# First norm's rows written at the end of the preceding pass, second norm's rows ahead of the rescaled residual, in a graph-attention and mixture-of-experts block

## The chip, the cores and the metric

One core of a Trainium2 chip runs the whole program. The metric is the device time of one execution in microseconds. The median of three runs of the kernel before is 1715.24 us (1714.30 to 1721.26).

## The reference

The input is x (128 graphs, 128 nodes, 128 features) and a boolean adjacency of 128x128x128. Cut to what is computed:

```
xn  = layernorm(x);  h = xn W^T, 4 heads of 32
e   = leaky_relu(a_src + a_dst^T, 0.2), masked by adj; alpha = softmax(e)
x1  = x + alpha h                                     # graph attention
z   = layernorm(x1)                                   # input of the block below, and its residual
hN  = rmsnorm(z, ln1);  q,k,v (4 query, 2 key heads), rope, causal softmax, y
x2  = z + y wo^T
f   = rmsnorm(x2, ln2);  router: softmax over 8 experts, the best two, weights normalized
out = x1 + x2 + sum over the two experts of weight * ((silu(f w1) * (f w3)) w2)    # inner width 341
```

## The kernel before, in words

All arithmetic is float32 except masks and small 0/1 matrices. Four graphs form a group; there are 32 groups. A software pipeline runs over passes, and the work of one pass is named by a stage, a part and sometimes an index:

- G: graph attention of group g. G.xn writes the normalized rows (VectorE), transposes them (TensorE) and copies them out (ScalarE); G.h projects; G.p1.j are the masked scores of graph j, with their maximum on VectorE and exp on ScalarE; G.o1.j transposes the probabilities, G.v1.j multiplies by the values; G.ot transposes back, scales, and GpSimd adds x (x1).
- A: causal attention of group a = g-1. A.hN writes and transposes the normalized rows; A.q, A.k, A.kk, A.v the projections, rope and their transposes; A.s2.j, A.o2.j, A.v2.j the four graphs; A.rb expands the reciprocal sums.
- T: group t = g-2. T.yT and T.wo give x2; T.ms (GpSimd) takes the mean squares that ScalarE left and writes the reciprocal root and the base of the output; T.f is the third norm; T.lg the router; T.rank the place of each token in its expert's list (slot); T.sc.i, i of 0..7, scatter the token rows into `routed`, one indirect DMA each; T.tab picks the next eight tiles.
- E: the eight expert tiles of wave w = g-4. E.l.r loads a tile of 128 rows, E.x.r transposes it, E.u.r does w1 and w3 (VectorE calls the second product g), E.t.r transposes the gated rows, E.d.r multiplies by w2, E.s.r scatter-adds to `out` (indirect DMA). F is the same for what the wave of the pass ahead left over: tiles 6 and 7.
- N.nx: loads, statistics and mask of group g+1. M.na: mean and variance of the group's x1, for A of the pass after.

Each engine has its own list of these steps, written out by hand in three tables: `FILLING` (lines 55 to 73, passes 0 to 5), `ORDER` (lines 75 to 93, passes 6 to 30), `DRAINING` (lines 95 on, pass 31 and after). `phase1` walks a table; a step whose stage isn't active in a pass is skipped. Engines meet only at semaphores: a step waits at its head, and what stands behind it in its engine's list waits with it.

What the steps around the change wait for: POOL's M.na (lines 414 to 417) waits for VectorE's statistics and writes the reciprocal roots `rr`; VectorE's A.hN waits for `rr` and writes, graph by graph, hN (line 703) and z (line 705), eight instructions; TensorE's A.hN waits for all of them. VectorE's G.xn (line 691) is the first step of a pass, four instructions. TensorE's T.wo is behind T.yT; TensorE's E.t.r and F.t.r wait for ys of the tile ahead (line 927, VectorE's step d), since both use one PSUM bank. POOL's scatter-adds are a chain: E.s.r waits until the DMA of the one ahead has landed (`zs`), and a tile's load on SP waits until the scatter-add eight tiles back has landed. POOL's T.sc.0 waits for `slot`. A wave's first load waits for the table and for the scatters T.sc of all groups that it can hold. SP's N.nx waits until the group ahead's x1 is there. In pass 2, ScalarE's T.rank scales w1 and w3 by ln2 (lines 591 and 592).

Of the kernel before, what the change touches and what calls it, by code (L numbers as in the profile page):

```python
# [33 lines left out]
GB = 4  # L34
# [22 lines left out]
        F.x.7 F.t.6 F.u.7 G.xn F.d.6 T.yT G.h A.hN G.p1.0 F.t.7 A.q E.x.0 T.wo E.u.0 G.p1.1 F.d.7 G.o1.0 E.x.1 A.k E.t.0 E.u.1 G.p1.2 E.d.0  # L57
        E.x.2 A.s2.0 E.t.1 E.u.2 T.f E.d.1 G.v1.0 T.lg E.x.3 G.o1.1 E.u.3 E.t.2 A.s2.1 T.rank G.v1.1 A.o2.0 E.d.2 E.x.4 G.p1.3 E.u.4 G.o1.2
        A.v2.0 E.t.3 E.x.5 G.v1.2 A.s2.2 E.d.3 A.o2.1 E.u.5 E.t.4 G.o1.3 A.s2.3 A.v2.1 G.v1.3 A.o2.2 E.x.6 G.ot E.d.4 E.u.6 A.v2.2 E.t.5
        A.o2.3 E.d.5 A.v2.3""".split(),  # L60
    "dve": """
        G.xn A.hN F.u.7 F.d.6 F.g.7 N.nx T.yT G.p1.0 A.q E.u.0 T.wo E.g.0 F.d.7 G.p1.1 E.u.1 A.kk E.g.1 E.d.0 T.f A.s2.0 G.p1.2 E.u.2 E.d.1
        E.g.2 T.lg E.u.3 A.s2.1 E.g.3 T.rank E.d.2 E.u.4 G.p1.3 E.g.4 A.s2.2 E.d.3 T.tab E.u.5 A.s2.3 E.g.5 G.ot E.d.4 A.rb E.u.6 E.g.6 M.na
# [13 lines left out]
        F.x.7 T.yT G.xn F.u.7 G.h F.t.6 A.hN G.p1.0 F.d.6 A.q E.x.0 T.wo F.t.7 E.u.0 G.o1.0 F.d.7 E.x.1 G.p1.1 E.u.1 E.t.0 A.k G.v1.0 E.d.0  # L77
# [1093 lines left out]
```

## Time and profile before

| | |
|---|---|
| median of three runs | 1715.24 us |
| the profiled execution | 1715.57 us |
| its span on the engines | 1713.8 us |
| granted TensorE clock, mean | 0.974 of full speed |
| busy: TensorE, VectorE, ScalarE, GpSimd | 1510.0, 1353.1, 1104.8, 946.2 us |
| indirect scatter-adds to `out` | 264, 1584 ns each on GpSimd's queue |
| indirect scatters to `routed` | 256, 1029 ns each |

In the tables of rows below PE is TensorE's matmul, PEld its weight load, DVE VectorE, ACT ScalarE, POOL GpSimd; L and a number is a line of the kernel. A row of a timeline has the start and the length in us, the engine, the line, the operation with its output and inputs, a count, and in brackets how long the engine sat idle before it and what ended that.

### The profile page before, as it was taken

The numbers are of one execution on the slowest core, as the hardware profiler recorded it, in microseconds if no ns is written. First come the engines' busy times: TensorE is split into PE (matmuls) and PEld (weight loads), VectorE is DVE, ScalarE is ACT, GpSimd is POOL, SyncE is SP. The second block draws the span as 40 slices with busy tenths as digits, with TensorE's granted clock in tenths as the row PEclk, the third lists the DMA queues.
The fourth block names the chain that finished last, engine by engine and source line by source line (L and its number), as shares of the span: only waits on it lengthen the run. The fifth ranks groups of instructions, "written<-read, shape, count | busy, mean of one in ns | idle before, by whom it ended". The sixth has DMA issues, their size and how long they took to land. (4 is left out here: it accounts for less than half of the span.)

```text
span 1713.8 us, 40681 instructions
## 1 busy us (share of the span) xinstructions
PE 1510.0 (88%) x10930; PEld 1130.0 (66%) x10930; DVE 1353.1 (79%) x4333; ACT 1104.8 (64%) x4356; POOL 946.2 (55%) x848
## 2 busy tenths in 40 slices
...
DMA packets 141737, 79.08 MB, mean 46 GB/s; under 512 B 31909, under 2 KB 137165, under 8 KB 141261
## 3 DMA queue, kind: packets, MB, share of 16 engines
...
q14 instruction: 122, 1.00, 0.2%
q10 hardware_dynamic: 960, 0.20, 0.1%
...
## 5 line engine op out<-in xcount | busy, mean ns | idle before, releaser
L460 POOL DMA_INDIRECT out<-ys,xt x264 | 418.3, 1584 | 501.7 <-DMA out<-ys,xt 360.1
L444 POOL DMA_INDIRECT routed<-fx,slot x256 | 263.5, 1029 | 130.4 <-issue 71.3
L1128 PEld LDWEIGHTS bank<-w_s,hsT 128*128 128x128 f32 (+1 forms) x1584 | 203.9, 192 | 49.5 <-issue 43.8
L1128 PE MATMUL bank<-w_s,hsT 128*128 (+1 forms) x1584 | 226.5, 279 | 8.6 <-ACT hsT L613 7.8
L1107 PE MATMUL bank<-w_s,xT 128*128 x528 | 205.4, 471 | 21.7 <-ACT xT L606 20.4
L549 ACT ACTIVATE p<-ub,nm 128x128 f32<-128x128 f32 x512 | 198.5, 391 | 33.5 <-DVE nm L769 32.7
L909 DVE SCALAR_TENSOR_TENSOR hg<-sg,bank 128x341 f32<-128x341 f32 x264 | 133.8, 507 | 84.8 <-ACT sg L600 83.3
L1111 PE MATMUL bank<-w_s,xT 128*128 x528 | 196.3, 454 | 0.0
L560 ACT ACTIVATE p<-bank,nm 128x128 f32<-128x128 f32 x512 | 180.0, 371 | 1.7 <-DVE nm L775 1.5
L600 ACT ACTIVATE sg<-bank 128x341 f32<-128x341 f32 x264 | 119.8, 454 | 94.1 <-PE bank L1107 92.1
L948 PE MATMUL bank<-ident,p 128*128 128x128 f32 x1024 | 156.8, 276 | 18.5 <-ACT yU L586 9.3
L606 ACT ACTIVATE xT<-bank 128x128 f32<-128x128 f32 x264 | 73.6, 279 | 149.3 <-PE bank L1094 148.2
L948 PEld LDWEIGHTS bank<-ident,p 128*128 128x128 f32 x1024 | 119.8, 141 | 62.4 <-issue 26.4
L1121 PE MATMUL bank<-ident,hu 128*128 128x128 f32 (+1 forms) x792 | 135.1, 280 | 28.8 <-DVE ys L927 19.5
L1022 PEld LDWEIGHTS bank<-xnT,wd 128*128 128x128 f32 x1024 | 138.4, 196 | 10.5 <-issue 5.9
L917 DVE TENSOR_TENSOR hu<-bank,hg 128x341 f32<-128x341 f32 x264 | 134.5, 509 | 12.1
L1022 PE MATMUL bank<-xnT,wd 128*128 128x128 f32 x1024 | 138.3, 279 | 0.0
L1121 PEld LDWEIGHTS bank<-ident,hu 128*128 128x128 f32 (+1 forms) x792 | 95.5, 146 | 64.8 <-DVE hu L917 35.5
L612 ACT ACTIVATE hsT<-bank 128x256 f32<-128x256 f32 x264 | 101.7, 385 | 55.4 <-PE bank L1121 54.6
L1111 PEld LDWEIGHTS bank<-w_s,xT 128*128 128x128 f32 x528 | 101.3, 192 | 51.9 <-issue 1.6
L1034 PE MATMUL bank<-kbd,qT 128*128 128x512 f32 x256 | 130.7, 592 | 0.0
L757 DVE TENSOR_TENSOR tb<-bank,hE 128x512 f32<-128x512 f32 x128 | 88.4, 690 | 49.8 <-PE bank L1022 46.5
...
## 6 DMA issues: line engine op xcount, KB each, us to landing
xt<-routed SPq DMA_DIRECT2D x264, 65.0 KB, 1.9
...
out<-ys,xt POOLq DMA_INDIRECT x264
routed<-fx,slot POOLq DMA_INDIRECT x256
...
```

The lines of the kernel that those rows point to most:

```text
L444: pool.indirect_dma_start(routed, bass.IndirectOffsetOnAxis(slot[p][:, i:i + 1], 0), fx[i // GB][p][:, i % GB, :], None).then_inc(S[f"sc{p ...
L460: pool.indirect_dma_start(out_rows, bass.IndirectOffsetOnAxis(xt[r][:, C:C + 1].bitcast(I32), 0), ys[r][:], None, compute_op=ALU.add, **bo ...
L549: last = act.activation(p1[j % 2][:, h, :], ub[j % 2][:, h, :], ACT.Exp, bias=nm1[:, j, h:h + 1], accum_out=sum1[:, j, h:h + 1])
L560: last = act.activation(p2[j % 2][:, h, :], a0[:, h * L:(h + 1) * L], ACT.Exp, bias=nm2[:, j, h:h + 1], accum_out=sum2[:, j, h:h + 1])
L909: dve.scalar_tensor_tensor(out=hg[r % 2][:], in0=sg[r % 2][:], scalar=1.0, in1=h1_p[:, 0:HID], op0=ALU.add, op1=ALU.mult).then_inc(S["hg"], 1)
L917: dve.tensor_tensor(hu[r % 2][:], h3_p[:, 0:HID], hg[r % 2][:], ALU.mult).then_inc(S["hu"], 1)
L948: last = pe.transpose(ps[:, j * 128:(j + 1) * 128], src[:, j, 0:128], ident[:])
L1022: last = pe.matmul(ps[:, h * L:(h + 1) * L], wd[:, h, :], xnT[:, j, :], start=False, stop=h == NH - 1)
L1107: pe.matmul(h1_p[:, 0:HID], xT[q][:], w1_s[:, bass.ds(e, 1), :].rearrange("c a n -> c (a n)"), start=True, stop=True).then_inc(S["h1"], 1)
L1111: pe.matmul(h3_p[:, 0:HID], xT[q][:], w3_s[:, bass.ds(e, 1), :].rearrange("c a n -> c (a n)"), start=True, stop=True).then_inc(S["h3"], 1)
L1121: last = pe.transpose(hs_p[0:n, c * 128:(c + 1) * 128], hu[r % 2][:, o:o + n], ident[:])
L1128: last = pe.matmul(y_p[:, 0:C], hsT[r % 2][0:n, c, :], w2_s[0:n, bass.ds(e, 1), c, :].rearrange("p a c -> p (a c)"), start=c == 0, stop=c ...
```

## The change

- VectorE's G.xn becomes N.xn: it writes the rows of group g+1, and stands near the end of pass g (for the first group, ahead of the loop).
- A.hN writes the four hN alone. z becomes a step A.z with a semaphore of its own, `z`; VectorE's T.wo and M.na and POOL's M.na and G.ot wait for it where they waited for hN or for nothing.
- All three tables are written anew. Besides the two moved steps, few neighbours change places in `ORDER`; `FILLING` and `DRAINING` change more.

```diff
@@ ORDER (after; the lines of before are in the listing above)
 "pe":   F.x.7 T.yT G.xn F.u.7 G.h A.hN F.t.6 G.p1.0 F.d.6 A.q E.x.0 F.t.7 T.wo E.u.0 G.o1.0 F.d.7 E.x.1 G.p1.1 E.u.1 E.t.0 A.k G.v1.0 E.d.0
         E.x.2 G.p1.2 T.f E.u.2 E.t.1 A.s2.0 E.d.1 E.x.3 T.lg G.o1.1 E.t.2 E.u.3 A.o2.0 E.d.2 A.s2.1 T.rank G.v1.1 A.v2.0 E.x.4 G.o1.2 E.u.4
         G.p1.3 G.v1.2 E.t.3 E.x.5 A.s2.2 E.d.3 A.o2.1 E.u.5 E.t.4 G.o1.3 A.s2.3 A.v2.1 G.v1.3 A.o2.2 G.ot E.x.6 E.d.4 A.v2.2 E.t.5 E.u.6
         A.o2.3 E.d.5 A.v2.3
 "dve":  A.hN T.yT A.z F.u.7 F.g.7 G.p1.0 F.d.6 A.q E.u.0 T.wo E.g.0 F.d.7 G.p1.1 E.u.1 T.f A.kk E.d.0 E.g.1 G.p1.2 E.u.2 A.s2.0 E.d.1 E.g.2
         T.lg E.u.3 E.d.2 A.s2.1 E.g.3 T.rank E.u.4 E.g.4 G.p1.3 A.s2.2 N.nx E.d.3 T.tab A.s2.3 E.u.5 G.ot E.g.5 E.d.4 A.rb M.na E.u.6 N.xn
         E.d.5 E.g.6
 "pool": F.s.6 T.ms F.s.7 E.s.0 E.s.1 E.s.2 T.sc.0 T.sc.1 T.sc.2 N.nx E.s.3 T.sc.3 T.sc.4 G.ot T.sc.5 T.sc.6 M.na T.sc.7 E.s.4 E.s.5
 "sp":   F.l.7 E.l.0 N.nx E.l.1 E.l.2 E.l.3 E.l.4 E.l.5 T.f E.l.6
@@ FILLING (after, cut)
 "pe":   G.xn T.yT F.x.7 F.t.6 G.h F.u.7 F.d.6 G.p1.0 A.hN F.t.7 T.wo A.q E.x.0
...
 "dve":  N.nx A.hN T.yT F.u.7 F.g.7 F.d.6 G.p1.0 T.wo A.q
...
         T.lg E.u.3 A.s2.1 E.g.3 E.d.2 T.rank E.u.4 G.p1.3 E.g.4 A.s2.2 E.d.3 T.tab A.s2.3 E.u.5 G.ot E.g.5 E.d.4 A.z N.xn M.na A.rb E.u.6
...
 "act":  ... G.p1.3 A.s2.2 A.o2.1 G.o1.3 E.u.5 T.rank E.t.4 G.v1.3 A.v2.1 A.s2.3 A.o2.2 E.x.6 A.v2.2 A.o2.3 E.t.5 E.u.6 A.v2.3
@@ DRAINING (after, cut)
 "dve":  A.hN T.yT F.u.7 F.d.6 F.g.7 G.p1.0 A.z A.q T.wo E.u.0
...
 "pool": T.ms F.s.6 F.s.7 E.s.0 E.s.1 T.sc.0 T.sc.1 T.sc.2 T.sc.3 T.sc.4 T.sc.5 T.sc.6 T.sc.7 E.s.2 G.ot E.s.3 M.na E.s.4 E.s.5 N.nx
 "sp":   F.l.7 E.l.0 E.l.1 E.l.2 E.l.3 E.l.4 E.l.5 E.l.6 N.nx T.f
@@ code
-                def xn_():
-                    dve.wait_ge(S["rstd"], g + 1)
+                def xn_():
+                    n, q = g + 1, 1 - p
+                    dve.wait_ge(S["rstd"], n + 1)
...
-                        dve.tensor_scalar(xn[:, j, :], xs[p][:, j, :], mv_g[:, j, 0:1], rstd[:, j:j + 1],
+                        dve.tensor_scalar(xn[:, j, :], xs[q][:, j, :], mv_g[:, j, 0:1], rstd[:, j:j + 1],
...
                 def hN_():
                     dve.wait_ge(S["norm_a"], a + 1)
                     if late(a, 1):
                         dve.wait_ge(S["hT_ps"], a)
-                    if late(a, 2):
-                        dve.wait_ge(S["x2"], a - 1)
                     for j in range(GB):
-                        dve.tensor_scalar(hN[:, j, :], x1[pa][:, j, :], mv_a[:, j, 0:1], rr[:, 1, j:j + 1],
-                                          ALU.subtract, ALU.mult)
-                        dve.tensor_scalar(z[pa][:, j, :], ..., ALU.subtract, ALU.mult).then_inc(S["hN"], 1)
+                        dve.tensor_scalar(hN[:, j, :], x1[pa][:, j, :], mv_a[:, j, 0:1], rr[:, 1, j:j + 1],
+                                          ALU.subtract, ALU.mult).then_inc(S["hN"], 1)
+                def z_():
+                    dve.wait_ge(S["norm_a"], a + 1)
+                    if late(a, 2):
+                        dve.wait_ge(S["x2"], a - 1)
+                    for j in range(GB):
+                        dve.tensor_scalar(z[pa][:, j, :], ..., ALU.subtract, ALU.mult).then_inc(S["z"], 1)
...
+                    dve.wait_ge(S["z"], 4 * t + 4)                 # in wo_
...
             begin()
+            steps(-1, 1)["xn"]()
```

## Rows read from the trace of the kernel before

**Rows 1.** Busy time and granted clock in passes 6 to 30 (window 262 to 1456).
```profile
262.00:1456.00 1194.00, 1129.04 (x8453) 856.66 (x8453) 1046.77 (x3351) 847.15 (x3376) 731.65 (x653) 1.00 0.26 47
```
**Rows 2.** Waits of TensorE in passes 6 to 29: total us, times, longest.
```profile
PE bank L948 <- DVE xn L691: 19.6, 24, 0.9
PE bank L1121 <- DVE ys L927: 15.4, 31, 1.5
PE bank L948 <- DVE z L705: 11.3, 24, 1.3
PE bank L1107 <- ACT xT L606: 3.2, 21, 0.2
```
**Rows 3.** Timeline of TensorE, start of pass 16.
```profile
739.21 0.66 PE L948 MATMUL bank<-ident,xn 128*128 128x128 f32 x4 [0.86 <-DVE xn L691]
...
742.69 0.66 PE L948 MATMUL bank<-ident,hN 128*128 128x128 f32 x4 [0.44 <-DVE z L705]
743.18 0.38 PE L1019 MATMUL bank<-mask,identb 128*128 128x512 bf16 x1
...
746.80 1.06 PE L979 MATMUL bank<-wo_s,yT 128*128 128x128 f32 x8
747.69 0.49 PE L1121 MATMUL bank<-ident,hu 128*128 128x128 f32 x3
748.02 0.78 PE L1107 MATMUL bank<-w_s,xT 128*128 x2
```
**Rows 4.** Timeline of VectorE, end of pass 15 and start of pass 16.
```profile
720.16 0.50 DVE L909 SCALAR_TENSOR_TENSOR hg<-sg,bank 128x341 f32<-128x341 f32 x1
720.76 0.52 DVE L917 TENSOR_TENSOR hu<-bank,hg 128x341 f32<-128x341 f32 x1
...
722.66 0.18 DVE L847 CAST slot<-slotf 128x8 int32<-128x8 f32 x1
...
738.05 1.11 DVE L691 TENSOR_SCALAR xn<-xs,mv_g,rstd 128x128 f32<-128x128 f32 x4
739.07 0.69 DVE L804 TENSOR_TENSOR yT<-bank,yU 128x512 f32<-128x512 f32 x1
740.49 0.35 DVE L703 TENSOR_SCALAR hN<-x,mv_a,rr 128x128 f32<-128x128 f32 x1 [0.73 <-POOL rr L417]
...
744.49 0.69 DVE L757 TENSOR_TENSOR tb<-bank,hE 128x512 f32<-128x512 f32 x1 [0.83 <-PE bank L1022]
...
746.55 0.34 DVE L927 TENSOR_SCALAR ys<-bank,xt 128x128 f32<-128x128 f32 x1
```
**Rows 5.** Timeline of POOL in pass 15; the last is of pass 31.
```profile
723.70 1.00 POOL L444 DMA_INDIRECT routed<-fx,slot  x1 [0.34 <-issue]
...
738.08 0.33 POOL L414 TENSOR_SCALAR va<-mv_a 128x4 f32<-128x4 f32 x1
...
1507.15 0.23 POOL L414 TENSOR_SCALAR va<-mv_a 128x4 f32<-128x4 f32 x1
```
**Rows 6.** POOL's groups in passes 6 to 30: count, busy us, mean ns, idle before by releaser.
```profile
L444 POOL DMA_INDIRECT routed<-fx,slot x201 | 207.3, 1031 | 68.9 <-issue 48.3 <-DVE slot L847 20.6
```
**Rows 7.** The filling passes: TensorE at the start of passes 1 (flips of xn) and 3 (G.h).
```profile
37.82 1.11 PE L948 MATMUL bank<-ident,xn 128*128 128x128 f32 x4 [4.47 <-DVE xn L691]
...
116.78 2.13 PE L988 MATMUL bank<-wh,xnT 128*128 128x132 f32 x8 [2.08 <-ACT xnT L482]
```
**Rows 8.** Timeline of ScalarE, pass 2.
```profile
111.06 2.56 ACT L591 ACTIVATE w_s<-w_s,ln2c 128x2728 f32<-128x2728 f32 x1
```
**Rows 9.** Timeline of POOL in passes 32 and 33; the last row is the last scatter-add.
```profile
1539.10 1.00 POOL L444 DMA_INDIRECT routed<-fx,slot  x1 [5.08 <-DVE slot L847]
...
1553.90 1.60 POOL L460 DMA_INDIRECT out<-ys,xt  x1 [0.30 <-issue]
...
1600.49 1.57 POOL L460 DMA_INDIRECT out<-ys,xt  x1 [3.68 <-issue]
...
1708.32 1.55 POOL L460 DMA_INDIRECT out<-ys,xt  x1 [2.54 <-DMA out<-ys,xt]
```

More of the change, by code:

```diff
@@ L56 @@
     "pe": """
[L57 to L60, printed above, removed]
+        G.xn T.yT F.x.7 F.t.6 G.h F.u.7 F.d.6 G.p1.0 A.hN F.t.7 T.wo A.q E.x.0 G.p1.1 F.d.7 E.u.0 G.o1.0 A.k E.t.0 E.x.1 G.p1.2 E.u.1 E.d.0
@@ L61 @@
+        A.s2.0 G.v1.0 E.x.2 E.t.1 T.f E.u.2 E.d.1 T.lg E.x.3 G.o1.1 E.t.2 E.u.3 A.s2.1 T.rank G.v1.1 E.d.2 E.x.4 G.p1.3 E.u.4 A.o2.0 G.o1.2
+        E.t.3 E.x.5 A.v2.0 G.v1.2 A.s2.2 E.d.3 A.o2.1 E.u.5 E.t.4 G.o1.3 A.s2.3 G.v1.3 A.v2.1 G.ot A.o2.2 E.d.4 E.x.6 A.v2.2 E.t.5 A.o2.3
+        E.u.6 A.v2.3 E.d.5""".split(),
     "dve": """
[L62 to L63 removed]
```

73 lines of the change are left out of this document (38 added, 35 removed).

## The prediction

> **What bounds the kernel now.** The granted clock and the busy times by stretch come first: passes 6 to 30 take 1194 of the 1714 us, the clock is full there, TensorE is busy 95% of them, VectorE 88%, POOL 61% [rows 1]. A pass takes about 47.7 us, so TensorE is idle some 2.6 us in it. The grouped waits of TensorE name them: 0.82 us for xn, 0.47 for hN (the row names z, the last of the eight), 0.64 for ys, 0.13 for xT (each over 24 passes) [rows 2]. The change goes at the first two, 1.29 us a pass, 31 us in all. Whether a gap of a busy engine is worth its length depends on what comes next, so the timelines are read against each other. Two facts stand out. VectorE reaches A.hN early and waits 0.73 us for `rr` [rows 4], in every pass; and POOL, from T.sc.0 at 723.70 on, has no wait until `rr` comes at 740.45 (VectorE's 740.49 less its start): 16.8 us of eight steps in a row [rows 4, 5]. T.sc.0 itself waits for `slot` in 15 of 25 passes, 1.4 us each [rows 6]. So the loop that sets a pass is: slot, 16.8 us of POOL, rr, hN, TensorE from A.hN on, router, rank, slot. In the other ten passes POOL is late by itself: in pass 15 slot was there at 722.84, T.sc.0 went at 723.70 [rows 4, 5]; there its chain of scatter-adds is the loop.
>
> **The start of a pass, step by step** (times of pass 16, `rr` kept at 740.45).
> - N.xn now stands ahead of E.d.5 and E.g.6, which took from 737.37 to 738.05: four instructions in 1.11 us [rows 4] from 737.37 end at 738.48, TensorE flips them at 738.53 in place of 739.21 [rows 3]: 0.68 earlier, 0.15 of the gap of 0.86 stays. No instruction is added.
> - A.hN: four in place of eight, (1.11 - 0.35)/3 = 0.255 apart, so the last ends at 740.49 + 0.77 + 0.35 = 741.61. TensorE flips at 741.66, not 742.69: 1.03 earlier. It is there at 742.25 - 0.68 - 0.35 (F.t.6 now comes behind) = 741.2, so this gap stays, at about 0.45. F.t.6 follows, and G.p1.0 starts at 741.66 + 0.49 + 0.35 = 742.50, not 743.18: 0.68 gained.
> - VectorE behind hN: yT, moved behind it, 0.60; z, 4 x 0.255 = 1.02; hg 0.60 until hu may start (as 720.16 to 720.76 [rows 4]), hu 0.43. That is 740.49 + 1.02 + 0.60 + 1.02 + 1.03 = 744.16 for tb, 0.33 earlier than 744.49. Before, VectorE had idled 0.83 us there; now TensorE's scores (744.49 - 0.68 = 743.81) are there first. z was hidden by nothing before either, but now it and yT stand between hN and the scores. ys of F.d.6 ends 0.33 earlier, at 746.56.
> - TensorE's F.t.7 needs this ys and now stands ahead of T.wo. Without a wait it comes at 746.80 - 0.68 = 746.12; ys lets it go at 746.56 + 0.15 = 746.71: a new wait of 0.59. Then 0.33 for t.7 and 0.89 for wo [rows 3]: E.u.0 at 747.93, against 748.02. Of 1.03 us gained at hN, 0.09 is left.
> - On the way to slot: E.u.2 no longer follows its own E.x.2 at once (0.13 a pass, the wait for xT [rows 2]); in VectorE's list a step now stands between hg and hu of tile 3, which hides 0.18 (0.60 less 0.42). Other changed neighbours in the list swap steps of equal length, and I put them at 0.
> Sum 0.40 us a pass, where slot is what POOL waits for: 15 x 0.40 = 6.0 us. Bounds: 25 x 1.03 = 26 us gained if F.t.7 finds its ys; a loss as in the third rival. I take 6 because every term but the two small ones is a sum of rows.
>
> SP and POOL: N.nx on SP moves behind E.l.0, so the load of the next group's x may wait there for x1, and E.l.1 to l.4 stand behind it. The x is used late in the pass, tile 1 behind all of tile 0's work, so I put this at 0; if x loads beside other scatter-adds than now, it can speed or slow POOL's chain in the ten passes where that is the loop, by no more than the same 0.40 each, 4 us either way. POOL's E.s.3 moves from behind to ahead of T.sc.3, T.sc.4: same sum to `rr`.
>
> **Filling passes.** In pass 1 TensorE waited 4.47 us for xn, which stood behind M.na and with it behind x1 [rows 7]. Now it follows og: 2.6 us earlier; ends 0.7 (hN still waits for the same `rr`) and 3.9. Pass 2: 0.8. Passes 4 to 6: gaps of xn and hN of 0.7 to 1.3 each, and T.yT now ahead of G.h waits for riE, later than before since z and xn stand ahead of it; I take 0.8 a pass, 2.4. Against it ScalarE's T.rank: two instructions of 2.56 us [rows 8] that stood ahead of A.v2.3 alone and cost TensorE 2.08 us at G.h [rows 7]; now they stand ahead of G.v1.3, A.s2.3 and A.o2.2, so og, x1 and `rr` of that pass come up to 5.1 later. 0 to +3.0 net, I take +2.0. Sum -3.8 us, range -9 to +2.
>
> **Draining passes.** The end is the chain of scatter-adds: from 1600.49 to 1708.32 there are 26 steps of 4.15 us, hardly one waiting for anything but the DMA ahead [rows 9]. T.ms comes first in POOL's list, so the third norm and slot come up to 5 us earlier; T.sc.0 had waited 5.08 us [rows 9]. Against it the eight T.sc, 1.29 us each (1.03 + 0.26 issue [rows 6]), now run in one block, where three scatter-adds had lain between them and hidden their landings: from T.sc.0 to E.s.4 14.8 us before (1539.10 to 1553.90), 8 x 1.29 + 2 x 4.08 = 18.5 after, +3.7 in each of passes 32 and 33. Going through both by this rule with slot 5 us earlier, E.s.5 of pass 33 comes at about 1598.4, 2.1 before 1600.49, and the tiles behind are loaded earlier, so that the excess of 4.15 over 4.08 goes by half, 0.9. Sum -3.0; ends -8 and +7.4.
>
> **Sum.** Against the profiled execution, 1715.57 us (span 1713.8 and 1.8 around it): 1715.57 - 6.0 - 3.8 - 3.0 = 1702.8. It lies 0.33 above the median of the runs shown, so 1702.5.
>
> **A rule weighed.** xn, yT and z run now beside other POOL work. When xn ran beside POOL's `va` this took 0.33 us, and 0.23 in pass 31 [rows 5]: a tenth. The Trainium skill, SBUF — State Buffer, section "SBUF: two separate sides", says that VectorE in certain modes and GpSimd share one pair of ports as an exclusive lock, and who starts first holds it for the whole instruction. By the row the sum stands; by that rule at its hardest the third rival comes out.
>
> **Rivals.**
> 1. POOL's chain of scatter-adds binds in all passes once slot is earlier; nothing is gained in passes 6 to 30. For it: ten passes are so now. Against: 15 waits of 1.4 us for slot, far over 0.40. 1715.57 - 3.8 - 3.0, that is 1708.8.
> 2. Both gaps go and no new one comes at F.t.7, as VectorE is faster behind hN than I add up, and POOL's chain has the room. About 1.0 us a pass: 25 us and 6.8, so 1684. Against: the idle 0.83 ahead of tb is all the room VectorE had.
> 3. Slower: four xn beside POOL's T.sc.6 hold it for their 1.02 us; `rr`, hN, ys and F.t.7 all come that much later. It decides from a delay of `rr` of 0.40 on. 25 x (1.02 - 0.40) = +15.5, and the filling gains nothing: 1715.57 + 15.5 - 3.0 = 1728.1. Against: the tenth above.
> 4. The block of eight T.sc costs its 3.7 twice and slot isn't earlier, as the mean squares come late: 1715.57 - 6.0 - 3.8 + 7.4 = 1713.2.
> That the change doesn't do what it says (xn or hN not earlier) falls together with rival 1.
>
> **Chances.** Forecast 0.45, rival 1 0.20, rival 2 0.10, rival 3 0.14, rival 4 0.11. A measurement of this kernel can tell 0.5%, 8.6 us, from no change. The forecast's own spread (1695 to 1710) leaves 0.40 of 0.45 below 1706.6; rival 2 is all below, rival 1 0.04; so 0.54 faster. Rival 3 gives 0.12 slower, rival 4 0.02: 0.14. The rest, 0.32, is no change. The range 1682 to 1719 holds all but rival 3 and a part of rival 2.
>
> **What would show it.** TensorE's wait for xn 0.1 to 0.2 a pass; its wait for hN still there, 0.4 to 0.6, at an L948 one microsecond after `rr`; tb of G.p1.0 with no idle time ahead; a new wait of L1121 for ys at F.t.7 of about 0.6. POOL's wait for slot shorter, not gone. Pass length 47.4 to 47.5. In pass 1 the wait for xn near 1.9; ScalarE's two scalings with `og` late behind them. E.s.5 of pass 33 some 12 us before 1600.49 (9.8 from the passes ahead, 2.1 of its own). Wrong it is if `rr` moves against T.sc.0 (16.8), if F.t.7 has no wait, or if T.sc.0 never waits for slot.

## The result and the profile after

The kernel after takes 1682.58 us (median of 8 runs, 1677.98 to 1686.35), the kernel before, timed beside it, 1718.25 us: ratio 0.979, 95% interval 0.9773 to 0.9807. It is 2.1% or 36 us faster; forecast were 13, with 1702.5 us. The direction held, the time lies at the very low edge of the range.

The profiled execution took 1680.59 us, with a span of 1678.8 us against 1713.8. The page of after, its span, busy times (parts 1) and the granted clock over 40 slices (part 2):

```profile
span 1678.8 us, 40771 instructions
...
PE 1501.4 (89%) x10930; PEld 1124.4 (67%) x10930; DVE 1348.7 (80%) x4333; ACT 1104.0 (66%) x4356; POOL 940.3 (56%) x848
...
PEclk8989999999999999999999999999999999998986
```

The clock is as before. The 35.0 us of span fall like this (a flip is a transpose on TensorE; a pass starts with its first flip of xn):

| Stretch | before | after | gained | forecast |
|---|---|---|---|---|
| start to pass 6 | 262.34 | 249.11 | 13.2 | 3.8 |
| passes 6 to 30 | 1194.1 (47.76 each) | 1173.7 (46.95 each) | 20.4 | 6.0 |
| pass 31 to the end | 257.4 | 256.0 | 1.3 | 3.0 |

Busy time and granted clock of after in passes 6 to 30; window, length, then busy us and instructions of PE, PEld, DVE, ACT, POOL, clock, DMA share, GB/s. It answers to [rows 1].

```profile
249.11:1422.77 1173.66, 1127.07 (x8455) 853.19 (x8454) 1039.61 (x3350) 846.16 (x3375) 724.68 (x652) 1.00 0.26 48
```

TensorE worked 1129 us before and 1127 after. What changed is its idle time, 65 us before and 47 after. The grouped waits of TensorE in the same window (total us, times, longest), against [rows 2]:

```profile
PE bank L1129 <- DVE ys L934: 15.1, 45, 0.5
PE bank L956 <- DVE hN L703: 11.9, 25, 0.6
PE bank L956 <- ACT yU L586: 6.7, 25, 0.3
PE bank L1102 <- DMA xt<-routed: 4.7, 6, 1.5
...
PE bank L956 <- DVE xn L693: 0.4, 2, 0.2
```

The wait for xn, 20.4 us over these 25 passes in before, is 0.4, and the one for xT, 3.4, is gone. The one for xt's DMA grew from 2.4 to 4.7; the others changed by 1 us or less. That some 20 us went at xn and 20.4 from the stretch doesn't make them the same time: xn_only below takes away nearly the same wait and gains a quarter of it.

One start of a pass, to be read against [rows 3] and [rows 4]. TensorE's timeline of after (start, duration, wait in brackets):

```profile
717.00 0.66 PE L956 MATMUL bank<-ident,xn 128*128 128x128 f32 x4
...
720.20 0.66 PE L956 MATMUL bank<-ident,hN 128*128 128x128 f32 x4 [0.49 <-DVE hN L703]
...
721.02 0.38 PE L1027 MATMUL bank<-mask,identb 128*128 128x512 bf16 x1
...
725.08 0.52 PE L1129 MATMUL bank<-ident,hu 128*128 128x128 f32 x3 [0.28 <-DVE ys L934]
725.44 1.06 PE L987 MATMUL bank<-wo_s,yT 128*128 128x128 f32 x8
726.33 0.74 PE L1115 MATMUL bank<-w_s,xT 128*128 x2
```

VectorE's timeline of the same stretch:

```profile
715.83 1.11 DVE L693 TENSOR_SCALAR xn<-xs,mv_g,rstd 128x128 f32<-128x128 f32 x4
...
718.83 1.32 DVE L703 TENSOR_SCALAR hN<-x,mv_a,rr 128x128 f32<-128x128 f32 x4 [1.21 <-POOL rr L417]
719.86 0.69 DVE L811 TENSOR_TENSOR yT<-bank,yU 128x512 f32<-128x512 f32 x1
720.46 1.16 DVE L711 TENSOR_SCALAR z<-x,mv_a,rr 128x128 f32<-128x128 f32 x4
...
722.55 0.68 DVE L764 TENSOR_TENSOR tb<-bank,hE 128x512 f32<-128x512 f32 x1
...
724.60 0.34 DVE L934 TENSOR_SCALAR ys<-bank,xt 128x128 f32<-128x128 f32 x1
```

xn is ready before TensorE asks for it. hN is one train of four, z stands behind yT, tb starts with no idle time ahead of it. POOL beside them:

```profile
712.80 1.27 POOL L437 TENSOR_TENSOR x<-xs,og 128x512 f32<-128x512 f32 x1
...
715.54 0.96 POOL L444 DMA_INDIRECT routed<-fx,slot  x1 [0.30 <-issue]
716.53 0.25 POOL L414 TENSOR_SCALAR va<-mv_a 128x4 f32<-128x4 f32 x1
...
717.12 1.67 POOL L417 TENSOR_TENSOR rr<-va,half 128x8 f32<-128x8 f32 x1
```

The loop of the forecast, cut at the same events in each kernel (us, mean of 24 passes, worked out from the timelines):

| Segment | before | moves | swaps | after |
|---|---|---|---|---|
| rr to the flips of hN | 2.24 | 1.40 | 2.24 | 1.41 |
| flips of hN to E.u.0 | 5.46 | 5.87 | 5.97 | 6.27 |
| E.u.0 to the flips of fx | 10.31 | 10.15 | 10.08 | 10.08 |
| flips of fx to the router | 4.25 | 4.36 | 3.77 | 3.81 |
| router to slot | 7.85 | 7.83 | 7.64 | 7.62 |
| slot to T.sc.0 | 0.88 | 1.02 | 1.08 | 1.18 |
| T.sc.0 to rr (POOL) | 16.76 | 16.62 | 16.71 | 16.54 |

A pass that nothing disturbs is shorter than the mean and repeats these segments closely. In before (pass 8) they are 2.23 + 5.33 + 10.33 + 4.18 + 7.69 + 0.86 + 16.77 = 47.39 us, in after (pass 9) 1.41 + 6.13 + 10.08 + 3.77 + 7.50 + 0.86 + 16.79 = 46.54. The 0.86 is the least time from slot to T.sc.0: there POOL was waiting for slot.

### The profile page after: what moved, and what is told of

It is laid out like the page before. It is cut to its first block and busy times, and to the rows that moved or that the text cites. A ratio compares the mean times of both kernels' runs of the same rounds, so it can differ in the third digit from the quotient of the medians.

```text
span 1678.8 us, 40771 instructions
## 1 busy us (share of the span) xinstructions
PE 1501.4 (89%) x10930; PEld 1124.4 (67%) x10930; DVE 1348.7 (80%) x4333; ACT 1104.0 (66%) x4356; POOL 940.3 (56%) x848
## 3 DMA queue, kind: packets, MB, share of 16 engines
q0 software_dynamic: 46208, 34.37, 14.4%
## 5 line engine op out<-in xcount | busy, mean ns | idle before, releaser
L444 POOL DMA_INDIRECT routed<-fx,slot x256 | 259.1, 1012 | 107.5 <-issue 77.2
L1136 PEld LDWEIGHTS bank<-w_s,hsT 128*128 128x128 f32 (+1 forms) x1584 | 204.1, 193 | 48.4 <-issue 43.7
L1136 PE MATMUL bank<-w_s,hsT 128*128 (+1 forms) x1584 | 231.0, 283 | 4.4 <-ACT hsT L613 3.6
L1115 PE MATMUL bank<-w_s,xT 128*128 x528 | 199.8, 460 | 3.2 <-ACT xT L606 1.8
L1119 PE MATMUL bank<-w_s,xT 128*128 x528 | 196.5, 454 | 0.3 <-DVE hu L924 0.2
## 6 DMA issues: line engine op xcount, KB each, us to landing
xs<-in_x SPq DMA_DIRECT2D x32, 256.0 KB, 3.0
out<-bs SPq DMA_DIRECT2D x32, 256.0 KB, 2.3
```

Of the source, the lines that this page charges most:

```text
L444: pool.indirect_dma_start(routed, bass.IndirectOffsetOnAxis(slot[p][:, i:i + 1], 0), fx[i // GB][p][:, i % GB, :], None).then_inc(S[f"sc{p ...
L1115: pe.matmul(h1_p[:, 0:HID], xT[q][:], w1_s[:, bass.ds(e, 1), :].rearrange("c a n -> c (a n)"), start=True, stop=True).then_inc(S["h1"], 1)
L1119: pe.matmul(h3_p[:, 0:HID], xT[q][:], w3_s[:, bass.ds(e, 1), :].rearrange("c a n -> c (a n)"), start=True, stop=True).then_inc(S["h3"], 1)
L1136: last = pe.matmul(y_p[:, 0:C], hsT[r % 2][0:n, c, :], w2_s[0:n, bass.ds(e, 1), c, :].rearrange("p a c -> p (a c)"), start=c == 0, stop=c ...
```

## The experiments

"Moves" and "swaps" are the first two kernels below. All times are medians; each ratio is to the kernel before, timed on the same chip. For every kernel the account of TensorE in passes 6 to 30, us a pass: the waits by what ended them, its busy time and its whole idle time.

| Kernel | pass | xn | hN | ys | xT | xt's DMA, hg | busy | idle |
|---|---|---|---|---|---|---|---|---|
| before | 47.76 | 0.81 | 0.47 | 0.63 | 0.13 | 0.17 | 45.16 | 2.60 |
| b_pool_less | 47.66 | 0.80 | 0.48 | 0.60 | 0.12 | 0.12 | 45.13 | 2.53 |
| xn_only | 47.54 | 0.06 | 0.80 | 0.58 | 0.14 | 0.26 | 45.20 | 2.34 |
| moves | 47.30 | 0.07 | 0.22 | 0.72 | 0.12 | 0.47 | 45.18 | 2.12 |
| m_d0g1 | 47.23 | 0.09 | 0.20 | 0.52 | 0.12 | 0.46 | 45.19 | 2.04 |
| m_dve | 47.59 | 0.05 | 0.21 | 0.52 | 0.10 | 0.50 | 45.46 | 2.12 |
| swaps | 47.53 | 0.76 | 0.74 | 0.38 | 0.00 | 0.09 | 45.09 | 2.44 |
| after | 46.95 | 0.01 | 0.48 | 0.60 | 0.00 | 0.26 | 45.08 | 1.86 |
| pe_before | 47.50 | 0.04 | 0.16 | 0.51 | 0.00 | 0.58 | 45.41 | 2.09 |
| act_before | 47.96 | 0.04 | 0.48 | 0.54 | 0.48 | 0.16 | 45.57 | 2.38 |
| by_row | 46.91 | 0.04 | 0.00 | 0.67 | 0.00 | 0.32 | 45.24 | 1.67 |
| pe_less | 46.56 | 0.07 | 0.48 | 0.57 | 0.00 | 0.18 | 44.66 | 1.90 |
| pool_less | 46.70 | 0.01 | 0.48 | 0.52 | 0.00 | 0.10 | 45.11 | 1.59 |
| both_less | 46.51 | 0.02 | 0.46 | 0.54 | 0.00 | 0.12 | 44.72 | 1.80 |

Kernels that share all lists of these passes differ little: before and fill_act 47.76 and 47.81, after, fillrank and drain_b 46.95, 47.01 and 46.94. A difference under 0.07 us a pass tells nothing.

### Moves or orders?

**moves**: the kernel after, all lists as in before except for the places of xn and z. VectorE's list of passes 6 to 30:

```
- G.xn T.yT A.hN F.u.7 ... M.na E.u.6 E.d.5 E.g.6
+ T.yT A.hN A.z F.u.7 ... M.na E.u.6 N.xn E.d.5 E.g.6
```

> The kernel after with every list of the kernel before, except that xn stands at the end of the preceding pass and z in its own step directly behind hN: the two moves alone. My theory (the reordered neighbours carry the gain of passes 6 to 30, since hN to E.u.0 gave only 0.02 us a pass and E.u.0 to slot 0.90): pass length 47.5 to 47.6, 4 to 6 us less in passes 6 to 30, the start of pass 6 some 4 us earlier, in all about 1709. Rival (the moves carry it, the neighbours' order is worth nothing, as I had put it): pass length 46.9 to 47.0, in all about 1690. In both TensorE's wait for xn falls below 0.2 us a pass.

1700.54 us, ratio 0.9883 (0.986 to 0.9906). Passes 6 to 30 took 1182.6 us, 11.5 less.

**swaps**: the lists of after with xn and z where before has them.

```
- A.hN T.yT A.z F.u.7 ... E.u.6 N.xn E.d.5 E.g.6
+ G.xn A.hN T.yT F.u.7 ... E.u.6 E.d.5 E.g.6
```

> The kernel before with the lists of the kernel after, but xn left at the head of its pass and z left inside the step of hN: the new orders alone. My theory (orders carry the gain): pass length 47.1 to 47.3, some 13 us less in passes 6 to 30, the start of pass 6 about 8 us earlier, in all about 1698. Rival (the moves carry it): pass length 47.7, in all about 1715. A third possibility is that each needs the other, as F.t.7 ahead of T.wo pays only with an earlier ys: then both this kernel and the one with the moves alone stay within 3 us of before in passes 6 to 30.

1705.67 us, ratio 0.9922 (0.9896 to 0.9947). Passes 6 to 30 took 1188.3 us, 5.8 less; pass 6 starts 4.6 earlier.

Both bets were too simple: of 20.4 us the moves give 11.5, the orders 5.8, and both together 3.1 more than the sum. Where the moves fall short is seen in TensorE's waits, first with the moves alone:

```profile
PE bank L1130 <- DVE ys L935: 18.1, 31, 1.5
PE bank L1103 <- DMA xt<-routed: 7.8, 11, 1.2
...
PE bank L957 <- DVE hN L704: 5.5, 23, 1.4
PE bank L1103 <- DVE hg L917: 4.0, 10, 1.2
...
PE bank L957 <- DVE xn L694: 1.7, 9, 0.2
```

and with the orders alone:

```profile
PE bank L949 <- DVE xn L692: 19.3, 25, 0.9
PE bank L949 <- DVE z L706: 18.5, 24, 0.8
PE bank L1122 <- DVE ys L928: 9.5, 29, 0.5
```

The moves take 18.7 us off xn and 6.2 off hN, and some 10 come back at ys, xt and hg. The orders take 6.3 off ys and 3.4 off xT, and 6.8 of that stands again at hN, which still waits for rr and for z between its rows.

The shortest pass tells more than the mean: 47.40 us in before, 46.48 with the moves, 47.27 with the orders, 46.53 in after. With the moves alone the undisturbed pass is already as short as after's. The 0.35 us that the orders add to the moves lies in the disturbed passes: nine are longer than 47.5 us with the moves, three in after.

**xn_only**: the kernel moves without A.z; z is written between the rows of hN. TensorE waits for hN's own semaphore, so no longer for the fourth z.

```
  for j in range(GB):
      hN[:, j] = ...   # then_inc hN
+     z[:, j] = ...    # then_inc z
```

> The kernel before with xn moved to the end of the preceding pass and nothing else; z stays between the instructions of hN. The loop theory of my prediction (hN waits for rr, which POOL gives 16.7 us after slot, so TensorE meets at hN the time it no longer waits at xn): TensorE's wait at hN grows from 0.47 to about 1.1 us a pass, passes 6 to 30 change by less than 3 us, 1715 to 1719. Rival (TensorE is busy 95% of these passes, each wait taken from it is time gained, and rr follows, since the router comes earlier too): the wait at hN stays near 0.5, 10 to 15 us less in passes 6 to 30, 1703 to 1708.

1704.22 us, ratio 0.9919 (0.989 to 0.9947), and 0.22 us a pass. The time is the rival's, the pass is between the two: of 0.75 us taken from xn, 0.33 appears at hN, as the loop would have it, and 0.22 is gained. But the edit did two things. With hN's own semaphore TensorE's flips come 1.98 us behind rr in place of 2.24, and these 0.26 us alone can make up the 0.22. So this run shows no gain that is the move of xn's own. Splitting z from hN gives the next 0.24 (47.54 to 47.30).

### Did POOL's row set ten of 25 passes?

POOL's row is what its list makes it do in turn, above all the eight scatter-adds of a wave, each waiting for the one ahead.

**b_pool_less**: the kernel before; tiles 1 and 6 are not added into the output but written to a spare place (their part is missing from it). Behind such a write the next scatter-add could start after 2.6 us, behind a scatter-add after 4.1 us (median), so the two give POOL's row nearly 3 us of room a pass, not the 4 expected.

```
+ if r in (1, 6) and not is_last(w):
+     pool.dma_start(spare, ys[r][:]).then_inc(S["zs"], 16)
+     return
```

> The kernel before with the scatter-adds of tiles 1 and 6 replaced by a plain DMA to a spare place, as above. My prediction took the row of scatter-adds to be the loop in ten of 25 passes and counted no gain there. If that is right, this kernel gains by it: 10 passes of 0.4 us or more, 1712 or less. Rival (in before TensorE's own waits set all 25 passes and the row has room): passes 6 to 30 stay within 2 us of before, 1718.

1706.93 us, ratio 0.9929 (0.9904 to 0.9953), but 8 us of the gain lie behind pass 31, where the row is the chain; passes 6 to 30 took 1191.6 us, 2.5 less: just over the rival's 2 and short of the theory's 4. POOL's group of T.sc in these passes (count, busy us, mean ns, idle before by releaser), against [rows 6]:

```profile
L446 POOL DMA_INDIRECT routed<-fx,slot x200 | 203.1, 1015 | 82.3 <-issue 44.7 <-DVE slot L852 37.6
```

With room in its row POOL waits for slot in every pass, 37.6 us in place of 20.6, and the mean pass is 0.10 shorter. Pass by pass (from TensorE's timelines): in before the ten passes with a late T.sc.0 took 47.69 us in the mean, their median 47.70; in b_pool_less the same ten have a median of 47.43. So POOL's row had cost them some 0.3 us each. It did so by way of slot: T.sc.0 starts 0.86 us behind slot in 24 of the 25 passes of before, in nine of these ten as well. But in eight of the ten slot itself came 7.85 to 8.09 us behind the router in place of 7.69; in b_pool_less it came at 7.68 in five of the eight. How POOL's scatter-adds hold up VectorE's steps there is not shown. The row did not keep these passes from gaining: in after the same ten took 46.92, 0.77 less, and the other fifteen 46.96, 0.85 less. The rival is nearer, and what is gained between rr and slot counts nearly in full in all 25.

**pe_less**, **pool_less**, **both_less** ask the same of after. pe_less leaves out the causal mask's product:

```
- pe.matmul(a0, identb, causal, start=True, stop=False)
- pe.matmul(a0, qT, kbd, start=False, stop=True)
+ pe.matmul(a0, qT, kbd, start=True, stop=True)
```

> The kernel after without the causal mask's product ahead of each of the four second scores (TensorE, 4 x about 0.3 us a pass): the second attention is then not causal. Four single edits of after all left passes 6 to 30 at 46.95 to 47.04 us. Theory (in after POOL's row of eight scatter-adds, each waiting for the DMA ahead, and eight T.sc is as long as the pass, so TensorE's time no longer decides): passes fall by at most 0.3 us, 1675 to 1682. Rival (TensorE sets the pass, its waits for ys and hN belonging to it): 1.2 us a pass less, 45.8, in all about 1648.

> The kernel after with the scatter-adds of tiles 1 and 6 replaced by a plain DMA of ys to a spare place (the output lacks these tiles), which should land some 2 us sooner each: POOL's row gets about 4 us of room a pass, its path from slot to rr stays. Theory (the row sets the pass): TensorE's waits for xt's DMA go and some of those for hg and hN, passes fall from 46.95 to 46.3 or less, in all below 1665. Rival (TensorE sets it): passes stay within 0.2 of 46.95, 1678 to 1683.

> Both edits of the two kernels above in one: no product with the causal mask, and tiles 1 and 6 without their scatter-add. If the row of scatter-adds is the only thing that held the kernel without the mask's product, passes fall to 45.3 to 45.8 and the whole to 1640 or less; if the loop over slot, POOL's 16.5 us, rr and hN is a third bound by itself, both edits together gain no more than the better one of them alone plus 5 us.

1672.01 us (ratio 0.9721, 0.9705 to 0.9737), 1671.99 (0.9724, 0.9703 to 0.9745) and 1663.47 (0.9662, 0.9646 to 0.9678). The product was worth less than I had put: TensorE's busy time fell by 0.42 us a pass, and the pass by 0.39, nearly one for one, with its idle time as it was. That is the rival's mechanism, TensorE's own work and its few waits setting the pass, but not its 1.2 us; the theory's 0.3 us and 1675 are missed as well. And the run doesn't part the rival from the loop, which shrank too: an undisturbed pass went from 46.54 to 46.27, 0.09 of it between the flips of fx and the router and 0.17 in POOL's stretch from T.sc.0 to rr. pool_less gives 0.25 us a pass, a little over its rival's bound and far from its theory. Its undisturbed pass is still 46.56, and 17 of 25 passes now take no more than 46.6, where 7 did in after; 7 us of its gain are behind pass 31 (249.0 against 256.0). Both together reach 46.51, 0.05 better than pe_less. That is what was expected of the loop over slot, rr and hN as a bound by itself, and far from the 45.3 to 45.8 of POOL's row as the only one. The two spare writes are worth a quarter of a microsecond a pass in after at most.

**poolsp**: after with before's lists of POOL and SP in passes 6 to 30.

```
- E.s.2 T.sc.0 T.sc.1 T.sc.2 N.nx E.s.3 T.sc.3 T.sc.4 G.ot
+ E.s.2 T.sc.0 T.sc.1 T.sc.2 N.nx T.sc.3 T.sc.4 E.s.3 G.ot
```

> The kernel after, but in passes 6 to 30 POOL's and SP's lists are those of before (E.s.3 behind T.sc.4, N.nx later on both). My prediction put this reordering at nothing; by it the time is that of the kernel after, 1682.6 within 3. Rival (E.s.3 ahead of T.sc.3 gives x1's addition a free run, 1.27 us in place of 1.88, so that slot to rr is 0.22 us shorter, and this chain sets the pass): 25 x 0.22 = 5.5 us more, 1688; if x, loaded beside other scatter-adds, matters as well, up to 1692.

1686.61 us, ratio 0.9793 (0.9777 to 0.981). The pass is 47.03, 0.08 more. x1's addition took 1.88 us again, but slot to rr grew by no more than 0.14 (17.72 to 17.86), and 0.08 x 25 = 2 us came of it. The time lies between the two bets; its ratio is after's, and 0.08 us a pass is hardly more than what can be told. The prediction's zero was off by some 2 us at most.

### Which of the swaps?

**wo_first** and **t1_first**, each one pair of TensorE's list turned back in after:

```
- F.t.7 T.wo E.u.0      - E.u.2 E.t.1
+ T.wo F.t.7 E.u.0      + E.t.1 E.u.2
```

> The kernel after, but in passes 6 to 30 TensorE's F.t.7 stands behind T.wo again, as in before. hN to E.u.0 took 6.27 us in after and 5.87 in the kernel with the moves alone, where this order holds. Theory: with 0.9 us of T.wo ahead of it F.t.7 finds its ys, so the wait of 0.28 a pass goes, hN to E.u.0 is 0.3 to 0.4 shorter, and the pass is as much shorter: 25 x 0.3, 1675. Rival: ys of F.d.7 and t of F.t.7 come later by T.wo's 0.9, the scatter-add F.s.7 and with it the row of scatter-adds is later, and the gain is given back behind E.u.0: 1682.6 within 3, or up to 1688.

> The kernel after, but in passes 6 to 30 TensorE's E.t.1 stands ahead of E.u.2 again, as in before. My prediction valued this swap at 0.13 us a pass (the wait of E.u.2 for xT): 25 x 0.13 = 3 us more, 1686. Theory now (the stretch from T.f's flips to the router was 4.25 us in before and 3.81 in after, as E.t.1 waited there for ys of tile 0 and no longer does): 0.44 a pass, 11 us more, 1693, with a wait of L1129 for ys of about 0.4 in place of the short ones.

1684.68 us (0.9813, 0.9788 to 0.9838) and 1680.27 us (0.9784, 0.976 to 0.9807); passes of 47.04 and 46.99. wo_first took the wait for ys at F.t.7 away in all passes, and its time is the rival's. In an undisturbed pass hN to E.u.0 did fall, from 6.13 to some 5.82, but E.u.0 to the flips of fx grew from 10.08 to some 10.38, so the two together kept their 16.2 us. And TensorE's wait for xt's DMA grew from 0.19 to 0.38 us a pass, which brings the mean of hN to E.u.0 back to 6.24 (6.27 in after). My 0.44 for E.t.1 fell too, and with it the prediction's 0.13 for the wait for xT there: flips of fx to the router took 3.91, not 4.25. The wait of 0.54 for the ys of tile 0, seen there in before, seems to need VectorE's old list as well.

**m_d0g1** adds to moves VectorE's E.d.0 ahead of E.g.1, **m_dve** VectorE's whole new list:

```
- T.f E.g.1 A.kk E.d.0      (m_d0g1, in VectorE's list)
+ T.f A.kk E.d.0 E.g.1
```

> The kernel with the two moves alone (before's lists elsewhere), and in passes 6 to 30 one swap more: VectorE's E.d.0 (ys of tile 0) ahead of E.g.1, as in after. In before, and with the moves alone, TensorE waits about 0.54 us at E.t.1 for that ys, in the stretch from the flips of fx to the router that took 4.36 us there and 3.81 in after. Theory (this swap carries most of what the orders added): that wait goes, the stretch is 0.4 shorter, passes 46.9 to 47.0, 8 us less than with the moves alone, 1692. Rival (what TensorE does not wait there it waits at the next place): 1700 within 2.

> The two moves alone and in passes 6 to 30 VectorE's whole list of after, TensorE's, ScalarE's, POOL's and SP's lists as in before. Theory (VectorE's order is what counts, the others' swaps are worth nothing): passes 46.9 to 47.0 as in after, 1692, and no better than with the one swap of E.d.0. Rival (the lists pay only together, as TensorE's order must match VectorE's): 47.2 to 47.4.

1700.39 us (0.9897, 0.9867 to 0.9927) and 1705.8 us (0.9927, 0.9898 to 0.9956); 47.23 and 47.59 a pass against 47.30 of moves. The single swap took 0.20 off ys and gave back all but 0.07. The whole list made things worse.

**pe_before** and **act_before** are after with TensorE's, and with ScalarE's, old list in passes 6 to 30. The part of ScalarE's that matters:

```
- T.wo G.o1.0 E.u.1 E.t.0 G.p1.1 G.v1.0 E.x.2 A.kk E.u.2 E.t.1 T.f
+ T.wo E.u.1 E.t.0 A.kk G.p1.1 E.x.2 E.t.1 E.u.2 T.f
```

> The kernel after, but TensorE's list of passes 6 to 30 is that of before (six pairs of neighbours the other way round), all other lists as in after. Theory (VectorE's new list pays only with TensorE's, which issues in the order in which VectorE's results come): the pass goes back to 47.4 to 47.6, as with VectorE's new list on old ones, 1695. Rival (TensorE's swaps are worth nothing, as two of them alone were): 46.95 to 47.1, 1683.

> The kernel after, but ScalarE's list of passes 6 to 30 is that of before (E.x.2 again behind A.kk and G.p1.1, T.lg behind G.o1.1, and others), all other lists as in after. Theory (ScalarE's place for the evictions of xT and hsT decides the stretch from the flips of fx to the router, 4.25 us with the old lists and 3.8 with the new): that stretch is 4.2 again, the pass 47.3, 1691. Rival: 46.95 to 47.1, 1683.

1695.75 us (0.9836, 0.9811 to 0.9862) and 1711.24 us (0.994, 0.992 to 0.9961): 47.50 and 47.96 a pass, 0.55 and 1.01 more than after. Both theories held, the second by more than I had said: with ScalarE's old list under new neighbours these passes are longer than in the whole old kernel (47.76). TensorE's row of E.u.2 in act_before:

```profile
747.62 0.28 PE L1103 MATMUL bank<-ident,xt 128*128 128x128 f32 x1
...
749.93 0.84 PE L1116 MATMUL bank<-w_s,xT 128*128 x2 [0.48 <-ACT xT L607]
```

and ScalarE's:

```profile
746.60 1.21 ACT L517 ACTIVATE kbd<-bank 32x512 f32<-32x512 f32 x2 [1.65 <-PE bank L1017]
747.83 0.40 ACT L550 ACTIVATE p<-ub,nm 128x128 f32<-128x128 f32 x1
...
749.51 0.28 ACT L607 ACTIVATE xT<-bank 128x128 f32<-128x128 f32 x1
```

TensorE has flipped xt at 747.62. ScalarE's list puts kbd and four exponentials ahead of the eviction, which comes at 749.51, and TensorE stands 0.48 us in every pass, about half of the 1.01. So here the worth of a swap was not a property of the pair: it was whether two engines meet in the same order.

**by_row**: after; TensorE waits for each row of hN instead of for all four.

```
- pe.wait_ge(S["hN"], 4 * a + 4)
+ for j in range(GB):
+     pe.wait_ge(S["hN"], 4 * a + j + 1)
      ... transpose of row j
```

> The kernel after, but TensorE's flips of hN wait for each of the four rows of hN by itself instead of for all four. VectorE writes them 0.255 us apart, so three of the four flips can run before the last is there and they end some 0.3 us sooner; TensorE's gap at hN, 0.45 us a pass, falls to about 0.15. Theory (TensorE sets the pass and each wait taken from it is time): 25 x 0.3 = 7.5 us less in passes 6 to 30, 1675. Rival (after stands at another bound, as four single edits left it at 46.95 to 47.04): 1682.6 within 2.

1682.26 us, ratio 0.9792 (0.9762 to 0.9823), 46.91 a pass: the rival. TensorE's timeline of by_row, pass 16:

```profile
722.95 0.99 PE L984 MATMUL bank<-ident,hN 128*128 128x128 f32 x4
...
728.49 0.52 PE L1132 MATMUL bank<-ident,hu 128*128 128x128 f32 x3 [0.41 <-DVE ys L935]
```

and VectorE's:

```profile
722.23 1.32 DVE L704 TENSOR_SCALAR hN<-x,mv_a,rr 128x128 f32<-128x128 f32 x4 [1.20 <-POOL rr L418]
728.00 0.34 DVE L935 TENSOR_SCALAR ys<-bank,xt 128x128 f32<-128x128 f32 x1
```

The gap at hN is gone (0.48 to 0.00). The flips themselves are spread out (0.99 us for four, 0.66 before), and F.t.7 waits 0.41 where it had waited 0.28, as its ys comes 5.8 us behind hN by VectorE's list alone. The mean wait at F.t.7 grew from 0.19 to 0.28 us. In an undisturbed pass rr to E.u.0 is 7.54 us in both kernels, 1.41 + 6.13 in after and 0.75 + 6.79 in by_row: TensorE flipped sooner, and the loop's next link came no sooner.

### The filling and the draining passes

Length of passes 0 to 5 in us:

| Kernel | 0 | 1 | 2 | 3 | 4 | 5 |
|---|---|---|---|---|---|---|
| before | 28.7 | 36.7 | 38.8 | 40.6 | 54.0 | 54.5 |
| moves | 28.6 | 36.5 | 38.6 | 41.1 | 55.9 | 50.8 |
| swaps | 28.9 | 37.1 | 44.4 | 40.3 | 47.6 | 50.2 |
| after | 27.0 | 35.2 | 43.7 | 38.3 | 45.5 | 50.3 |
| fillrank | 28.6 | 35.2 | 38.2 | 42.6 | 45.4 | 50.6 |
| fill_act | 28.9 | 36.7 | 38.8 | 40.6 | 52.5 | 51.1 |

**fillrank**: after, ScalarE's T.rank at its old place in passes 0 to 5.

```
- E.u.5 T.rank E.t.4 G.v1.3 A.v2.1 ... E.u.6 A.v2.3
+ E.u.5 E.t.4 G.v1.3 A.v2.1 ... E.u.6 T.rank A.v2.3
```

> The kernel after, but in passes 0 to 5 ScalarE's T.rank (two scalings of 2.56 us) stands where it stood before, ahead of A.v2.3 alone, not ahead of E.t.4, G.v1.3, A.v2.1, A.s2.3. My theory (those 5.1 us delay og of pass 2, which grew from 38.8 to 43.7 us while its neighbours shrank): pass 2 is 3 to 5 us shorter again, pass 3 gives back 0 to 2 (TensorE waits at its start as before), in all 1679 to 1681. Rival (the length of pass 2 comes from elsewhere, so this moves nothing or only shifts the wait into pass 3): 1682.6 within 1.

1684.9 us, ratio 0.9778 (0.9756 to 0.9799): nearer the rival. Pass 2 is 5.5 shorter, pass 3 is 4.3 longer, so that 1.2 us of the theory's gain is left. Pass 6 starts at 249.72 in place of 249.11 all the same, as pass 0 took 28.6 us in place of 27.0. The scalings cost most of their 5 us wherever they stand; late, the cost shows at G.h of pass 3, where TensorE waits 2.93 us for xnT.

Passes 4 and 5, by contrast, lost 12.8 us, and 10.7 of it with the orders alone. TensorE's rows of before with a wait for xT in pass 4:

```profile
165.59 0.84 PE L1107 MATMUL bank<-w_s,xT 128*128 x2 [1.27 <-ACT xT L606]
172.71 0.84 PE L1107 MATMUL bank<-w_s,xT 128*128 x2 [0.89 <-ACT xT L606]
178.63 0.84 PE L1107 MATMUL bank<-w_s,xT 128*128 x2 [1.08 <-ACT xT L606]
184.13 0.84 PE L1107 MATMUL bank<-w_s,xT 128*128 x2 [0.93 <-ACT xT L606]
```

ScalarE's of before at the second of them:

```profile
171.86 0.38 ACT L612 ACTIVATE hsT<-bank 128x256 f32<-128x256 f32 x1 [2.48 <-PE bank L1121]
172.14 0.26 ACT L613 ACTIVATE hsT<-bank 85x128 f32<-85x128 f32 x1
172.29 0.27 ACT L606 ACTIVATE xT<-bank 128x128 f32<-128x128 f32 x1
```

TensorE's list has E.x.1 ahead of E.t.0, ScalarE's has E.t.0 ahead of E.x.1. ScalarE idles 2.48 us for hsT while the flipped xt lies ready, and TensorE then waits for it. With the one of 0.69 us at tile 6 and pass 5's, there are ten such waits, 10.5 us in all; after has none.

**fill_act**: the kernel before with this one thing mended.

```
- T.wo E.t.0 E.x.1 E.u.1 ... E.t.1 E.x.2 E.u.2
+ T.wo E.x.1 E.t.0 E.u.1 ... E.x.2 E.t.1 E.u.2
```

> The kernel before, but in passes 0 to 5 ScalarE evicts xT of tiles 1 and 2 ahead of hsT of tiles 0 and 1 (E.x.1 ahead of E.t.0, E.x.2 ahead of E.t.1), the order in which TensorE issues them. In before TensorE waits 0.89 and 1.08 us for xT at E.u.1 and E.u.2 in both passes 4 and 5, because ScalarE stood at hsT. Theory (passes 4 and 5 are set by TensorE's lists and such mismatches of two engines' orders carry the 10.7 us that the new orders gained there): these four waits go, 3.9 us less in passes 4 and 5, 1714. Rival (slot and the mean squares, for which POOL waits 7 us there, set those passes): nothing, 1718 within 1.5.

1711.28 us, ratio 0.997 (0.9953 to 0.9987). Passes 4 and 5 are 4.9 shorter. ScalarE of fill_act at the same place:

```profile
169.78 0.25 ACT L607 ACTIVATE xT<-bank 128x128 f32<-128x128 f32 x1
...
172.35 0.38 ACT L613 ACTIVATE hsT<-bank 128x256 f32<-128x256 f32 x1 [2.32 <-PE bank L1122]
```

The theory held: an order of two lists against each other, readable in the trace of before, was worth 5 us in two passes. The waits alone don't add up to that: the two of 0.89 are gone, those of 1.08 still stand at 0.66, and all ten fell by 2.7 us. And of the 10.7 us that the new orders gained there, this edit shows half.

**drain_b**: after with before's lists from pass 31 on (xn and z as in after).

```
- T.ms F.s.6 F.s.7 E.s.0 E.s.1 T.sc.0 ... T.sc.7 E.s.2 G.ot E.s.3 M.na E.s.4
+ F.s.6 F.s.7 T.ms E.s.0 E.s.1 T.sc.0 E.s.2 T.sc.1 E.s.3 T.sc.2 ... T.sc.7 E.s.4
```

> The kernel after, but passes 31 and later with the lists of before (xn and z moved as in after). My prediction gave the new lists 3.0 us there. By it the stretch from the start of pass 31 to the end, 256.0 us in after and 257.4 in before, becomes 259. Rival (the row of scatter-adds sets the end with either list): 256 to 258.5, and the time of after, 1682.6 within 2.

1681.22 us, ratio 0.9779 (0.9754 to 0.9805), 255.0 us from pass 31 on: the rival's time, and a stretch 1 us below its bounds. POOL of drain_b, T.sc.0 of pass 32, then E.s.5 of pass 33 and the last scatter-add:

```profile
1504.11 1.00 POOL L445 DMA_INDIRECT routed<-fx,slot  x1 [4.87 <-DVE slot L855]
...
1565.99 1.59 POOL L461 DMA_INDIRECT out<-ys,xt  x1 [3.76 <-issue]
...
1673.00 1.55 POOL L461 DMA_INDIRECT out<-ys,xt  x1 [2.49 <-DMA out<-ys,xt]
```

and the same three of after:

```profile
1501.31 1.00 POOL L444 DMA_INDIRECT routed<-fx,slot  x1 [0.83 <-DVE slot L854]
...
1565.98 1.54 POOL L460 DMA_INDIRECT out<-ys,xt  x1 [3.60 <-issue]
...
1673.18 1.54 POOL L460 DMA_INDIRECT out<-ys,xt  x1 [2.54 <-DMA out<-ys,xt]
```

With after's lists slot comes earlier and T.sc.0 starts 2.8 us sooner (2.2 counted from the start of pass 31), and the block of eight gives all of that back. Over all kernels with after's draining lists and full scatter-adds this stretch took 254.5 to 259.5 us, so the 1.3 us between before and after can be chance.

## Why the prediction missed

The profiled execution took 22.2 us less than the 1702.8 forecast for it: 14.4 of them in passes 6 to 30, 9.4 in the filling passes, less 1.7 in the draining ones.

**The count of passes, 15 of 25.** This step failed. It took POOL's late starts [rows 5, 6] for a second loop, in which nothing is gained. But the 0.86 us from slot at 722.84 to T.sc.0 at 723.70 are what lies between the two in the other passes too. b_pool_less gave that row room and these ten passes shrank by some 0.3 us; in after they gained 0.77 us each, as against 0.85 in the other fifteen. Counting all 25 gives 10.0 in place of 6.0 us.

**0.40 us a pass, which measured 0.82.** This step failed too, and it is the larger part. The terms, against the table of segments. hN to E.u.0: forecast 0.09 gained from rr to E.u.0, measured 2.24 + 5.46 - 1.41 - 6.27 = 0.02; right, with the first flips 0.83 earlier for the 1.03 forecast. The gap at hN was forecast at 0.45 and is 0.48; tb had no idle time ahead; the new wait at F.t.7 was forecast at 0.59 and is 0.28 in pass 16 and 0.19 in the mean. What is wrong is the last point, E.u.0 to slot: 0.31 forecast, 0.90 measured (22.41 less 21.51; 0.85 in an undisturbed pass). "Other changed neighbours swap steps of equal length, and I put them at 0" is the sentence that failed. With swaps this path is 0.92 shorter; with moves, 0.07. Also POOL's sc.0 to rr, put at no change, is 0.22 shorter, while slot to T.sc.0 is 0.30 longer. The lists alone gave 0.23 a pass and, on top of the moves, 0.35.

**The form of the loop.** The chain slot, rr, hN, router is there, and the runs that give POOL room speak for it as the bound of an undisturbed pass: T.sc.0 waits for slot in all 25 passes of b_pool_less, 14 of which take 47.40 to 47.46 us, and in 23 of pool_less. by_row and wo_first fit it: each took a wait from TensorE, the loop's next link came no sooner, and nothing was gained. xn's 0.81, priced at nothing by itself, isn't refuted by xn_only, whose 0.22 us its other edit can explain. What the chain leaves out are the disturbed passes, which put the mean 0.36 us over the shortest pass in before and 0.42 in after. There TensorE's own account is the one to read, 45.1 us of work, and waits: it shows the waits for xt's DMA, ys and hg that come and go with the lists. Of the rivals the second was nearest, both gaps closing for 1.0 us in 25 passes, 1683.8 us; but its mechanism did not happen: the gap at hN stayed.

**Filling, -3.8 forecast, -13.2 measured.** Pass 1 was forecast to lose 2.6, with a wait for xn of 1.9 in place of 4.47 [rows 7]; it lost 1.5, with a wait of 2.83. The scalings of w_s [rows 8], put at +2.0 net, made pass 2 4.9 longer and pass 3 2.3 shorter, 2.6 net with all else that changed there; by fillrank their new place costs 1.2. Passes 4 and 5 got 1.6 for a measured 12.8: the ten waits for xT were in the trace and not read, as I had looked at the starts of passes alone. 1.7 us is pass 0, which took 28.5 to 28.9 in nearly all other kernels, the first loads' time and no gain.

**Draining, -3.0 forecast.** The 1.3 us gained can't be told from nothing, and drain_b with the old lists was no slower. Both halves were seen, the earlier slot and the dearer block; the sum was off, and E.s.5 of pass 33 lies 143.2 us behind the start of pass 31, 0.9 less than before, for 2.1 forecast.

**The rivals' rule.** xn beside T.sc.6 took 1.11 us as before, `va` beside it 0.25, rr 1.67: none of these was held up. The exclusive lock that the Trainium skill, SBUF — State Buffer, section "SBUF: two separate sides", describes for VectorE and GpSimd did not show as a blocked instruction here; the third rival fell.

**What stays open.** Which pairs carry the 0.35 us a pass that the orders add to the moves: no single pair did, VectorE's list alone lost, TensorE's and ScalarE's are each worth 0.55 and 1.01 once the others are new. That it lies in disturbed passes is shown; why the new lists disturb fewer is not, though TensorE's wait for xt's DMA fell from 0.31 to 0.19 us a pass. Nor does a run tell what keeps hN to the flips of fx at 16.2 us in after and in wo_first; the edits of wo_first and by_row together were not tried.

No kernel of these that leaves nothing out beats after by more than its interval.
